# Routing of the second expert stage by groups of 512 tokens, the first two groups inside attention's last head

### What does this kernel compute?

```python
def _L0_ffn_ref(x, rW, rb, W1, b1, W2, b2, sW1, sb1, sW2, sb2):       # 8 experts, top 2, 2 shared, hidden 512
    sh = _gelu(jnp.einsum('td,sdh->sth', xf, sW1) + sb1[:, None, :])
    shared = (jnp.einsum('sth,shd->std', sh, sW2) + sb2[:, None, :]).mean(axis=0)
    gates = xf @ rW + rb
    topk_vals, topk_idx = jax.lax.top_k(gates, TOP_K)
    topk_probs = jax.nn.softmax(topk_vals, axis=-1)
    ...
    y = jnp.einsum('eth,ehd->etd', _gelu(jnp.einsum('td,edh->eth', xf, W1) + b1[:, None, :]), W2) + b2[:, None, :]
    return shared + jnp.einsum('te,etd->td', w, y)

x = x + 0.5 * _L0_ffn_ref(_layernorm(x), ...)
x = x + _L0_attn_ref(_layernorm(x), w_kv_down, w_kv_up, w_q, w_out)
x = x + 0.5 * _L0_ffn_ref(_layernorm(x), ...)
```

### What was edited?

In the second stage, every expert gets a region of 2048 rows in a new buffer `x_regions` (four pages of 512 rows each), so that a row's place depends only on the tokens ahead of it. The groups are then normalised, turned, gated, chosen, counted and scattered one by one: groups 0 and 1 behind steps of the last head, groups 2 and 3 between the shared experts' units (`late_groups` on VectorE, calls by unit on TensorE). ScalarE rounds each group's transposed rows (`round_group`), VectorE copies them. The routed units load their rows from a page whose number is computed (`page_u`) and read into a register. `x_regions` is filled from a constant part of SBUF by six DMAs, one in each of pairs 1 to 6. The copy of the rows for the second choice goes from a DMA to GpSimd. The choice of experts (`choose_first`, `choose_second`) and the places (`place_group`) are the former operations on 4 tiles instead of 16; `units_places` computes units and pages from the counts at the end. In the first stage the choice of experts now comes ahead of the splitting of groups 1 to 3. The number of units, the experts' products and attention stay as they were.

```diff
+    PAGES = E * GROUPS
+    FILL_ROWS, FILL_TIMES = 43, 24
+    STATS_LAG, APPLY_LAG, TURN_LAG, GATES_LAG, SPLIT_X_LAG = 17, 19, 21, 23, 23
+    CHOOSE_LAG, CHOOSE_2_LAG, COUNT_LAG, PLACE_LAG, PLACE_2_LAG = 24, 25, 26, 27, 28
...
+                if f == 0:
+                    sp.dma_start(xs[i % XS], x_sorted[i * BANK:(i + 1) * BANK, :].rearrange("(a p) c -> p a c", p=P))\
+                      .then_inc(xs_loaded[i % XS], 16)
+                else:
+                    page = sp.value_load(page_u[0:1, i:i + 1], min_val=0, max_val=PAGES - 1)
+                    sp.dma_start(xs[i % XS], x_regions.rearrange("(n r) c -> n r c", r=BANK)[bass.ds(page, 1)]
+                                 .rearrange("o (a p) c -> p (o a) c", p=P)).then_inc(xs_loaded[i % XS], 16)
...
+            def fill_regions(part):
+
+                times = FILL_TIMES // (PAIRS - 2)
+                if part == 0:
+                    sp.wait_ge(constant_parts, 5)
+                rows = x_regions.rearrange("r c -> (r c)").rearrange("(p n k) -> p n k", p=FILL_ROWS, k=T)
+                sp.dma_start(rows[:, part * times:(part + 1) * times, :],
+                             k_rows["B"][2:2 + FILL_ROWS, :].bitcast(F32).rearrange("p (o k) -> p o k", o=1)
+                             .broadcast_to([FILL_ROWS, times, T])).then_inc(regions_filled, 16)
...
+                if isinstance(p, int) and 1 <= p < PAIRS - 1:
+                    fill_regions(p - 1)
...
+            def copy_group(g):
+
+                tiles = slice(g * GQ, g * GQ + GQ)
+                pool.wait_ge(xn_ready, GROUPS * 2 + g + 1)
+                pool.tensor_copy(x_rows[:, tiles, 1, 0:P], x_rows[:, tiles, 0, 0:P]).then_inc(second_rows, 1)
+
+            def scatter_group(g):
+                if g == 0:
+                    pool.wait_ge(regions_filled, 16 * (PAIRS - 2))
+                for k in range(TOP):
+                    pool.wait_ge(group_placed, TOP * g + k + 1)
+                    if k:
+                        pool.wait_ge(second_rows, g + 1)
+                    for a in range(g * GQ, g * GQ + GQ):
+                        pool.indirect_dma_start(x_regions, bass.IndirectOffsetOnAxis(place_u[:, k, a:a + 1], 0),
                                                 x_rows[:, a, k, :], None).then_inc(x_scattered, 16)
...
             pair_body(PAIRS - 1, last=True)
             for g in range(GROUPS):
                 rstd(2, g)
-            scatter_x(1)
+                copy_group(g)
+                if g:
+                    scatter_group(g - 1)
+            scatter_group(GROUPS - 1)
...
+            def late_groups(u, ht):
+
+
+                if (u, ht) == (0, 1):
+                    apply(2, 2)
+                    invert(PAIRS, -1)
+                if (u, ht) == (0, 3):
+                    copy_group(2)
+                if (u, ht) == (1, 0):
+                    split_xnT(1, 2)
+                if (u, ht) == (1, 2):
+                    normalise(PAIRS, -1)
+                if (u, ht) == (1, 3):
+                    choose_first(2)
+                if (u, ht) == (2, 0):
+                    choose_second(2)
+                if (u, ht) == (2, 1):
+                    add_projected(PAIRS - 1, GROUPS - 1, bank[5])
+                if (u, ht) == (2, 3):
+                    return_group(GROUPS - 1)
+                    dve.wait_ge(returned, GROUPS)
+                    stats(2, 3)
+                if (u, ht) == (3, 0):
+                    place_group(2, 0)
+                    apply(2, 3)
+                if (u, ht) == (3, 1):
+                    place_group(2, 1)
+                if (u, ht) == (3, 3):
+                    copy_group(3)
+                if (u, ht) == (4, 0):
+                    split_xnT(1, 3)
+                if (u, ht) == (4, 3):
+                    choose_first(3)
+                if (u, ht) == (5, 0):
+                    choose_second(3)
+                if (u, ht) == (5, 3):
+                    place_group(3, 0)
+                if (u, ht) == (6, 0):
+                    place_group(3, 1)
+                if (u, ht) == (6, 2):
+                    units_places(1)
+
             def ffn(f):
-                for g in range(GROUPS):
-                    cols = slice(g * BANK, (g + 1) * BANK)
-                    dve.wait_ge(xnT_copied, GROUPS * 2 * f + g + 1)
-                    dve.wait_ge(xnT_rounded, GROUPS * f + g + 1)
-                    ins = dve.tensor_tensor(xnT_lo[:, cols], xnT[:, cols], xnT_hi[:, cols].bitcast(F32), ALU.subtract)
-                ins.then_inc(xnT_split, 1)
                 if f == 0:
+                    split_xnT(0, 0)
                     dve.wait_ge(b1_mm, 1)
                     link(dve.tensor_copy(b2T, bank[5][:, ALL * HT:ALL * HT + ALL]))
                     dve.tensor_copy(b1T, bank[5][:, 0:ALL * HT].rearrange("p (e h) -> p e h", h=HT)).then_inc(b1T_ready, 1)
-                choices(f)
-                first_places(f)
+                    choices()
+                    for g in range(1, GROUPS):
+                        split_xnT(0, g)
+                    first_places()
...
+            def route_group(n):
+
+                g = group_behind(n, STATS_LAG)
+                if g is not None:
+                    dve.wait_ge(returned, g + 1)
+                    stats(2, g)
+                g = group_behind(n, APPLY_LAG)
+                if g is not None:
+                    apply(2, g)
+                g = group_behind(n, TURN_LAG + 1)
+                if g is not None:
+                    copy_group(g)
+                g = group_behind(n, SPLIT_X_LAG)
+                if g is not None:
+                    split_xnT(1, g)
+                g = group_behind(n, CHOOSE_LAG)
+                if g is not None:
+                    choose_first(g)
+                g = group_behind(n, CHOOSE_2_LAG)
+                if g is not None:
+                    choose_second(g)
+                g = group_behind(n, PLACE_LAG)
+                if g is not None:
+                    place_group(g, 0)
+                g = group_behind(n, PLACE_2_LAG)
+                if g is not None:
+                    place_group(g, 1)
...
             split_prob(PAIRS, -1)
-            stats(2, 0)
-            stats(2, 1)
-            apply(2, 0)
-            invert(PAIRS, -1)
+            dve.wait_ge(returned, GROUPS - 1)
             stats(2, 2)
-            apply(2, 1)
-            apply(2, 2)
-            normalise(PAIRS, -1)
-            add_projected(PAIRS - 1, GROUPS - 1)
-            return_group(GROUPS - 1)
-            dve.wait_ge(returned, GROUPS)
-            stats(2, 3)
-            apply(2, 3)
             ffn(1)
             for g in range(GROUPS):
                 add_routed(1, g)
...
+            def turn_group(g):
+
+                pe.wait_ge(xn_ready, GROUPS * 2 + g + 1)
+                for t in range(GQ):
+                    ins = pe.transpose(bank[5][:, t * P:(t + 1) * P], x_rows[:, g * GQ + t, 0, 0:P], ident[:])
+                ins.then_inc(xnT_mm, 1)
+
...
+            def count_group(g):
+
+                pe.wait_ge(group_chosen, g + 1)
+                counts = chosen_b[:].rearrange("p a e -> p (a e)")
+                begin, end = g * GQ * E, (g * GQ + GQ + (g == GROUPS - 1)) * E
+                pe.matmul(bank[4][:, P + begin:P + end], earlier_b[:], counts[:, begin:end], start=True, stop=False)
+                for back in range(1, end // E):
+                    at = max(begin, back * E)
+                    ins = pe.matmul(bank[4][:, P + at:P + end], ones_b[:], counts[:, at - back * E:end - back * E],
+                                    start=False, stop=back == end // E - 1)
+                ins.then_inc(group_counted, 1)
...
                 for u in range(SHARED):
                     first_layer(u)
-                    if u == 0:
+                    if u == 0 and f == 0:
                         route()
-                    else:
+                    if f:
+
+                        if u == 0:
+                            turn_group(2)
+                        if u == 1:
+                            gate_group(2)
+                        if u == 2:
+                            count_group(2)
+                            return_group(GROUPS - 1)
+                        if u == 3:
+                            turn_group(3)
+                        if u == 4:
+                            gate_group(3)
+                        if u == 5:
+                            count_group(3)
+                    if u:
                         second_layer(u - 1)
+                    if f and u == 1:
+                        out_project(PAIRS - 1, GROUPS - 1, dst=bank[5])
                     for g in RETURN_AT.get(u, []):
                         return_shared(g)
...
             for n in range(-WEIGH_LAG, 0):
                 weigh(PAIRS, n)
-            transpose_xn(2, range(GROUPS - 1))
-            pe.wait_ge(returned, GROUPS - 1)
-            for g in range(GROUPS - 1):
-                gates(1, g)
```

(152 more changed lines are left out.)

116 lines of the change are left out of this document (73 added, 43 removed).

### What did one profiled run look like?

The page is one execution under the profiler, slowest core; times in us unless marked ns, Lnnn a source line. Parts: engine busy times, 40 slices in busy tenths (PEclk is TensorE's granted clock), DMA queues, the critical chain, the costliest instruction groups (busy, mean ns, idle before and its releaser), DMA issues.

```text
span 1439.7 us, 20587 instructions
## 1 busy us (share of the span) xinstructions
PE 1304.4 (91%) x6142; PEld 916.8 (64%) x6142; DVE 1130.8 (79%) x2455; ACT 1020.1 (71%) x2052; POOL 419.1 (29%) x415
## 2 busy tenths in 40 slices
PE   7979928899999999999999999999999999698992
PEld 5758814566666656666665665666666566577881
DVE  7967756787896987889689798878979886676774
ACT  4858803677778778787867868787786878376880
POOL 5726655302213031130203203031230300173663
PEclk9989967799999999999999999999999999699996
DMA  9877521101011020101102010110101102134653
GB/s 320 277 248 260 174 64 30 34 15 42 11 43 27 23 46 9 41 15 44 38 11 47 9 38 20 38 41 12 43 9 42 39 10 74 34 103 151 231 178 94
DMA packets 81518, 107.45 MB, mean 75 GB/s; under 512 B 24217, under 2 KB 65875, under 8 KB 73970
## 3 DMA queue, kind: packets, MB, share of 16 engines
q1 hardware_dynamic: 75520, 97.69, 23.2%
q0 software_dynamic: 5888, 8.46, 1.8%
HBM read 62.63 MB, written 27.74 MB: 63 GB/s over the span
## 4 chain that ended last, share of the span: by engine, by line
PE 64%; DVE 9%; issue 7%; ACT 7%; POOL 6%; DMA 5%; SPq 1%; POOLq 0%; DVEq 0%; ACTq 0%
PE bank L1528 7%; PE bank L1458 7%; PE bank L1530 7%; PE bank L1529 7%; PE bank L1505 6%; PE bank L1506 6%; POOL x_sorted L644 4%; PE bank L1431 4%; DMA sums<-raw 3%; DVE w_hi L1193 2%; PE bank L1436 2%; PE bank L1267 2%; PE bank L1542 2%; PE bank L1268 2%; ACT w_hi L830 2%
## 5 line engine op out<-in xcount | busy, mean ns | idle before, releaser
L1193 DVE TENSOR_TENSOR w_hi<-hbuf,w_hi 128x512 fp32r<-128x512 f32 (+3 forms) x640 | 420.0, 657 | 96.3 <-ACT w_hi L830 54.8
L828 ACT ACTIVATE hbuf<-bank 128x512 f32<-128x512 f32 (+3 forms) x640 | 343.1, 536 | 208.6 <-PE bank L1506 99.5
L830 ACT ACTIVATE w_hi<-bank 128x512 fp32r<-128x512 f32 (+3 forms) x640 | 340.0, 531 | 0.0
L1130 DVE TENSOR_REDUCE max_part<-bank 128x1 f32<-128x512 f32 x384 | 261.0, 684 | 24.0 <-PE bank L1458 19.8
L688 POOL TENSOR_TENSOR k_cross_B<-qk_stage,k_rows_B 64x512 fp32r<-64x512 f32 x32 | 42.5, 1327 | 375.8 <-ACT k_rows_B L779 375.6
L1127 DVE CUSTOM_DVE_ANT_0 bank<-bank,mask_qk 128x128 f32<-128x128 f32 (+3 forms) x256 | 125.3, 493 | 33.3 <-PE bank L1458 32.9
L651 POOL DMA_INDIRECT y_parts<-xn,row_u x120 | 118.4, 986 | 113.6 <-DVE xn L962 85.0
L1528 PE MATMUL bank<-w_hi,w_lo 128*65 128x512 f32 (+1 forms) x320 | 127.4, 398 | 17.5 <-DVE w_hi L1193 16.4
L1458 PE MATMUL bank<-w_lo,w_hi 65*128 65x512 f32 (+2 forms) x320 | 138.3, 445 | 2.5 <-DVE max_part L1130 1.7
L1505 PE MATMUL bank<-w_hi,w_lo 67*128 67x512 f32 (+1 forms) x320 | 125.0, 391 | 9.8 <-ACT w_hi L830 6.0
L688 POOL TENSOR_TENSOR xnT_lo<-qk_stage,w_lo 64x512 fp32r<-64x512 f32 x32 | 41.1, 1283 | 303.2 <-ACT qk_stage L787 302.9
(11 more groups left out here) (218 smaller groups left out, 2761.9 us busy)
## 6 DMA issues: line engine op xcount, KB each, us to landing
w_hi<-w_split SPq DMA_DIRECT2D x17, 1024.0 KB
w_lo<-w_split SPq DMA_DIRECT2D x15, 1024.0 KB
xnT<-x_sorted SPq DMA_DIRECT2D x30, 258.0 KB, 5.2
w_split<-split SPq DMA_DIRECT2D x6, 1024.0 KB, 4.8
qk_stage<-in_L_ffn_W SPq DMA_DIRECT2D x16, 256.0 KB, 6.1
qk_stage<-y_parts SPq DMA_DIRECT2D x16, 256.0 KB, 4.8
xnT_lo<-w_lo SPq DMA_DIRECT2D x8, 512.0 KB, 4.9
xnT_hi<-w_hi SPq DMA_DIRECT2D x8, 512.0 KB, 6.5
```

What stands on the lines that cost most here:

```text
L828: act.activation(prob[:, n % 2, 0:width], bank[n % 2][:, 0:width], ACT.Exp, scale=SCALE)
L830: act.activation(prob_hi[:, n % 4, 0:width], bank[n % 2][:, 0:width], ACT.Exp, scale=SCALE)\
L1130: dve.reduce_max(max_part[:, i, part:part + 1], src, axis=AX.X).then_inc(mx_read, 1)
L1193: dve.tensor_tensor(prob_lo[:, n % 2, 0:width], prob[:, n % 2, 0:width], prob_hi[:, n % 4, 0:width].bitcast(F32), ALU.subtract).then_inc(p ...
```

### How fast was the old version?

| what | value |
|---|---|
| median of 3 runs | 1436.21 us (1435.67 to 1437.73) |
| the profiled execution, its own time | 1441.48 us |
| its span in the trace | 1439.7 us |
| TensorE busy | 1304.4 us (91%) |
| VectorE busy | 1130.8 us (79%) |
| ScalarE busy | 1020.1 us (71%) |
| GpSimd busy | 419.1 us (29%) |
| VectorE, subtraction of 512 columns (L1193) | 657 ns (mean over its forms) |
| mean moved by DMA over the span | 75 GB/s |

### Did it help?

With the change the kernel takes 1767.16 us (median of 4 runs, 1765.42 to 1770.03), against 1435.94 us before (4 runs): a ratio of 1.23 with a 95% interval of 1.2283 to 1.2318. The profiled execution took 1766.01 us, its span is 1764.0 us, 324.3 more than before.

The account below looks back on a forecast made before the run. Hand-over latency, not an engine, was taken to bound the kernel where the change acts. 81 us would become 57 + 7 + 2 = 66, 15 less, with about 1 to the fill: 1422 us, 8 in 10 between 1409 and 1432.

Parts of the forecast that it names:

- The fill of 8.5 MB is spread over six pairs while their DMA engines are nearly idle: 0 to 2 us.: Filling the expert regions during six attention pairs, with DMA engines nearly idle, was to cost 0 to 2 us.
- The low-clock passage of 26 us goes: Between attention's last matmuls and the shared experts' first, the 26 us from 1228.6 to 1254.7 and the low clock go.
- The last head loses about 7 us to VectorE: In the last head, two groups add about 17 us to VectorE within some 22: about 7 us of delay.
- The shared stage takes about 57 us, 59 with the last scatters: The shared stage grows from 46 us to about 57 and becomes VectorE's, at 56; last scatters may add 2.
- the routed rows themselves, given 2 us: At the routed stage's start, group 3's last eight scatters, with landing and load, may hold it 2 us.
- The balance without the fill: From 1228.6 to 1309.8, 81 us become 57 + 7 + 2 = 66, so 15 us less.
- The strongest way to slower: Groups' chains hold each other up, shared stage over 70 us, clock falls, last head loses 15: about 1442 us; slower 0.06.

### Why was the prediction wrong?

The prediction was 1422 us, faster; the kernel took 1767.16. The main cause is the fill of the expert regions. Put alone into the kernel before, the fill took it to 1766.11 us; cut into 32 rows, so that it ran on all DMA engines, and moved in halves into gaps of the queue, with everything else of the change in place, it left the kernel at 1439.56, level with before (ratio 1.0002, 0.999 to 1.0014).

- **The step that failed: "The fill of 8.5 MB is spread over six pairs while their DMA engines are nearly idle: 0 to 2 us."** The kernel lost 328 us up to the last pair, 54.7 for each of six fills, and 53.6 to 53.8 of these were one wait. The DMA engines were idle, but the fill did not use them: with its 43 rows the DMA share was 0.06 at 27 GB/s, one engine of sixteen, and 1.4 MB took over 50 us. With the same bytes in 32 rows the share was 0.94 to 1.02, and the loss fell to 52 us (1490.71 us against 1438.93); with 43 rows in pieces half as long it stayed (1769.29 us). The Trainium skill, "DMA: Bandwidth & Descriptors", section "Why a DMA increments its semaphore by 16 and not by 1", states how many engines a copy gets: the largest number up to 16 that divides the slowest dimension on both sides. For 43 rows that is one, for 32 sixteen. The trace agrees in both cases; other counts were not tried.
- **It failed a second time, on the place in the queue.** A DMA off the compute engines was taken to be off the path. SyncE issued each fill 0.5 to 2 us ahead of the DMA that spreads the softmax sums of unit 1. VectorE takes its instructions in order, so it stood at the reciprocal of these sums for 53.8 us, and with it TensorE and ScalarE (no busy time from 420 to 430 us). Even the fill in 32 rows, over all engines, left six waits of 7.6 to 9.1 us (47.2 us together), as it stood in the queue with two copies of 512 KB ahead of it and the sums behind; halved and issued where the queue has over 7 us to spare, it left the waits at 9.9 us, against 9.0 before. Issued on ScalarE's queue, the fill in 43 rows still cost 110 us (1549.27 us), because each small DMA then took about 6 us. The Trainium skill, "DMA: Bandwidth & Descriptors", section "Queues, rings and completion order", has each DMA engine take turns between queues, a packet at a time. The run on ScalarE's queue agrees: 6 us against 1.7, but not 54.
- **The low-clock passage of 26 us goes: held.** Attention's last matmul is followed at once by the shared experts' first (1568.4 us in the trace after), and the granted clock over the shared stage is 0.97, where the passage before had 0.53.
- **The last head loses about 7 us to VectorE: too small.** From the last pair's load of output weights to attention's last matmul it is 94.8 us against 84.6, so 10.2. Of these 4.6 are TensorE's own added work (86.75 us busy against 82.15), which the sum had left out; 5.6 are idle time, and TensorE's waits for VectorE's probability splits rose from 1.5 to 5.1 us. The sum did not follow from its own figures either: at 6.8 of 10 us busy, VectorE has 7 of 22 us free, so 17 us of added work would cost 10. VectorE's added work measured 13.7 us (78.44 against 64.78), so that 10 comes out is partly chance.
- **The shared stage takes about 57 us, 59 with the last scatters: too small.** It takes 66.7. The 51 us that it was said to take before were TensorE's busy time (51.4); it lasted 55.1. VectorE's work was sized about right (56 us forecast, 52.3 measured), but the stage did not become VectorE's: VectorE is idle 14 of the 66.7 us and TensorE 12, against 4 before. Each late group goes through TensorE, ScalarE, VectorE and GpSimd in turn, between instructions that every engine takes in order, so no engine's sum is the stage's time. TensorE waits 3.8 us for the normalised rows of the late groups, and 2.6 us while VectorE computes units and pages from the counts (1618.3 to 1624.1 us) ahead of a split that TensorE needs; the routed rows themselves, given 2 us, are waited for only 0.7. This cause is read from the trace; no run isolates it.
- **The balance without the fill.** 10.2 us lost in the last pair, 13.1 won behind it: about 3 in the trace where 15 were forecast. With the fill in the gaps of the queue, the trace has 2.1 us lost up to the last pair (1147.5 against 1145.4), 10.2 in it, and 12.4 won behind it (67.4 against 79.8), and the timed runs show no gain. The loss of 331 us is the fill's: alone it took the kernel before as high.
- **The strongest way to slower** was sought in the groups' chains, at 1442 us. The passage that was studied is 81 us long and could not have lost 331; the loss came in six pairs that the prediction had dismissed in one sentence.

### What carries over to other kernels?

Before a bulk DMA is called free, divide its bytes by the rate of the engines that its shape really gets (here 27 GB/s for 43 rows, about 200 for 32, shared with what else runs), and see which small DMA stands behind it in the queue and which in-order engine waits for that one. A hidden transfer belongs in a gap of the queue longer than itself, in parts. Where short steps on several engines are threaded through a stage, size the stage by the hand-overs as well as by the busiest engine: 52 us of VectorE took 66.7.

### What did the runs show of the hardware that was not expected?

- A 1.4 MB DMA from 43 rows runs at a DMA share of 0.06, one engine of sixteen, and 26 to 27 GB/s, for pieces of 8 KB and of 4 KB alike; from 32 rows it uses all of them: with two copies of 512 KB beside it, 172 to 233 GB/s.
- Behind such a DMA from 43 rows, the issue of a 2 KB DMA on the same queue held SyncE for 18.2 to 34.1 us, where 0.5 is usual.
- While one engine is busy with a long DMA of another queue, DMAs of 2 KB take 6.05 to 6.5 us, and up to 12.6 behind two copies of 512 KB of their own queue, instead of 1.7.
